# Unpacking the source side's edge records as they lie for one stage of a graph kernel, and ordering them for another

## The diff under test

`unpack` gets a flag for records of five fields, from which it rebuilds the other node with two more passes of VectorE (the node's high bits are the low five bits of field 2). The program calls it for the source's records too, between `bucket_edges` and `order_tiles`, and writes a plan of its own, `by_source_plain`. The backward attention stage reads this plan instead of the first two words of `by_source`. `order_tiles` itself is not touched.

```diff
-def unpack(nc, tag, quads, order):
-    F = 3
+def unpack(nc, tag, quads, order, numbered):
+    F = 5 if numbered else 3
...
+        a_i, b_i = sb("a_i", [P, NG, QS], I32), sb("b_i", [P, NG, QS], I32)
...
+        s_whole, s_low = sem("whole_number"), sem("low_bits")
...
                 dve.wait_ge(s_in, 16)
-                nc.vector.scalar_tensor_tensor(node[:, :, :], raw[:, :, 1, :], 128.0, raw[:, :, 2, :], ALU.mult, ALU.add
-                                               ).then_inc(s_node, 1)
+                if numbered:
+                    nc.vector.tensor_copy(a_i[:, :, :], raw[:, :, 2, :]).then_inc(s_whole, 1)
+                    dve.wait_ge(s_whole, 1)
+                    nc.vector.tensor_scalar(b_i[:, :, :], a_i[:, :, :], 31, None, ALU.bitwise_and).then_inc(s_low, 1)
+                    dve.wait_ge(s_low, 1)
+                    nc.vector.scalar_tensor_tensor(node[:, :, :], b_i[:, :, :], 256.0, raw[:, :, 1, :], ALU.mult, ALU.add
+                                                   ).then_inc(s_node, 1)
+                else:
+                    nc.vector.scalar_tensor_tensor(node[:, :, :], raw[:, :, 1, :], 128.0, raw[:, :, 2, :], ALU.mult, ALU.add
+                                                   ).then_inc(s_node, 1)
...
+        by_source_plain = nc.dram_tensor("by_source_plain", (P, 2, NT), I32).ap()
         by_source = nc.dram_tensor("by_source", (P, 5, NT), I32).ap()
...
         bucket_edges(nc, const, "t_", a["dst"], a["src"], target_quads, target_groups, False)
-        unpack(nc, "ut_", target_quads, by_target)
+        unpack(nc, "ut_", target_quads, by_target, False)
         bucket_edges(nc, const, "s_", a["src"], a["dst"], source_quads, source_groups, True)
+        unpack(nc, "us_", source_quads, by_source_plain, True)
         order_tiles(nc, const, "os_", source_quads, by_source)
...
-            gat_edges(nc, const, "e0b_", by_source, source_groups, tables[1], ed, shift, acc)
+            gat_edges(nc, const, "e0b_", by_source_plain, source_groups, tables[1], ed, shift, acc)
```

## What the kernel has to compute

```python
_o = jnp.argsort(dst, stable=True)
src, dst = src[_o], dst[_o]

# layer 0: two graph attentions, one along the edges and one against them
def _gat_conv(x, W, a_src, a_dst, b, src, dst):
    h = (x @ W).reshape(n, H, C_OUT)
    e_src = jnp.sum(h * a_src[None], -1)
    e_dst = jnp.sum(h * a_dst[None], -1)
    e = jax.nn.leaky_relu(e_src[src] + e_dst[dst], SLOPE)
    m = jax.ops.segment_max(e, dst, num_segments=n)
    ex = jnp.exp(e - m[dst])
    denom = jax.ops.segment_sum(ex, dst, num_segments=n)
    att = ex / denom[dst]
    msg = h[src] * att[:, :, None]
    return jax.ops.segment_sum(msg, dst, num_segments=n).reshape(n, H * C_OUT) + b
out_fwd = _gat_conv(x, W1, a_src1, a_dst1, b1, src, dst)       # sums by dst
out_bwd = _gat_conv(x, W2, a_src2, a_dst2, b2, dst, src)       # sums by src
# layer 1: sums of neighbours by dst; layer 2: one more attention by dst
# layer 3: attention of queries over edge features, softmax and sums by src
```

## The kernel as it stood

| what | us |
|---|---|
| time before, median of 3 | 18713.24 |
| lowest and highest of the 3 | 18664.58 and 18730.6 |
| the profiled execution's own time | 18678.59 |
| its span, first to last instruction | 18676.9 |
| VectorE (DVE) busy | 12350.6 (66%) |
| TensorE (PE) busy | 12586.5 (67%) |
| GpSimd (POOL) busy | 10240.5 (55%) |
| mean granted TensorE clock (1 is full speed) | 0.803 |

### Its profile

The page is one execution under the profiler, slowest core; times in us unless marked ns, Lnnn a source line. Parts: engine busy times, 40 slices in busy tenths (PEclk is TensorE's granted clock), DMA queues, the critical chain, the costliest instruction groups (busy, mean ns, idle before and its releaser), DMA issues. The chain is left out here.

```text
span 18676.9 us, 357130 instructions
## 1 busy us (share of the span) xinstructions
PE 12586.5 (67%) x89676; PEld 11774.4 (63%) x89677; DVE 12350.6 (66%) x40180; ACT 7630.6 (41%) x23224; POOL 10240.5 (55%) x10138
## 2 busy tenths in 40 slices
PE   0211358677777677777677776477777768888887
PEld 0111137577777577777667766367777757777776
DVE  8979977588888588888711111268888745555554
ACT  0000136355555355555444443045555524444442
POOL 1643630366666366666467776356666635555553
PEclk8555666698998788888899998588888868888876
DMA  0000000211111422222477776322212422222223
GB/s 7 1 17 1 2 6 0 56 48 47 48 47 47 39 49 48 47 48 47 44 231 242 242 244 195 29 53 48 48 48 48 45 49 76 77 76 76 76 74 53
DMA packets 569423, 1251.07 MB, mean 67 GB/s; under 512 B 197214, under 2 KB 232372, under 8 KB 567348
## 3 DMA queue, kind: packets, MB, share of 16 engines
q0 software_dynamic: 353280, 764.27, 19.8%
q1 hardware_dynamic: 215220, 478.93, 7.4%
HBM read 994.07 MB, written 248.40 MB: 67 GB/s over the span
## 5 line engine op out<-in xcount | busy, mean ns | idle before, releaser
L823 POOL DMA_INDIRECT e0f_rows<-table,e0f_idx x1856 | 1821.9, 982 | 1851.1 <-ACT e0f_idx L838 953.4
L1821 POOL DMA_INDIRECT e_rows<-kv_rows,e_idx x1856 | 1833.8, 988 | 1689.1 <-PE e_sum_ps L1947 880.0
L823 POOL DMA_INDIRECT e_rows<-table,e_idx x1856 | 1802.8, 971 | 1254.2 <-issue 568.6
L823 POOL DMA_INDIRECT e0b_rows<-table,e0b_idx x1856 | 1827.7, 985 | 1118.7 <-issue 547.9
L1436 POOL DMA_INDIRECT e_rows<-h_rows,e_idx x1856 | 1806.8, 973 | 888.4 <-issue 539.8
L1538 DVE TENSOR_TENSOR gat_acc<-gat_acc,e_sum_ps 128x128 f32 x464 | 133.4, 288 | 1749.7 <-PE e_sum_ps L1505 1741.5
L942 DVE CUSTOM_DVE_ANT_0 e0f_junk<-e0f_es_ps,e0f_far 128x512 bf16<-128x512 f32 x1856 | 1204.2, 685 | 129.6 <-ACT e0f_far L853 62.2
L942 DVE CUSTOM_DVE_ANT_0 e_junk<-e_es_ps,e_far 128x512 bf16<-128x512 f32 x1856 | 1204.1, 685 | 114.0 <-ACT e_far L853 57.2
L942 DVE CUSTOM_DVE_ANT_0 e0b_junk<-e0b_es_ps,e0b_far 128x512 bf16<-128x512 f32 x1856 | 1204.2, 685 | 113.3 <-PE e0b_es_ps L898 64.0
L913 PE MATMUL e0f_sum_ps<-e0f_rows,e0f_hot 128*128 128x132 f32 x3712 | 612.5, 314 | 665.0 <-DVE e0f_rows L981 664.6
L913 PE MATMUL e0b_sum_ps<-e0b_rows,e0b_hot 128*128 128x132 f32 x3712 | 634.7, 322 | 597.0 <-DVE e0b_rows L981 596.5
(11 more groups left out here) (528 smaller groups left out, 35770.2 us busy)
## 6 DMA issues: line engine op xcount, KB each, us to landing
kv_rows<-e_both SPq DMA_DIRECT2D x403, 528.0 KB
e_raw<-in_edge_attr SPq DMA_DIRECT2D x403, 256.0 KB
e_raw<-in_edge_attr_n SPq DMA_DIRECT2D x403, 256.0 KB
e0f_rows<-table,e0f_idx POOLq DMA_INDIRECT x1856
e0b_rows<-table,e0b_idx POOLq DMA_INDIRECT x1856
e_rows<-h_rows,e_idx POOLq DMA_INDIRECT x1856
e_rows<-table,e_idx POOLq DMA_INDIRECT x1856
e_rows<-kv_rows,e_idx POOLq DMA_INDIRECT x1856
```

Source lines behind the costliest of these rows:

```text
L823: nc.gpsimd.indirect_dma_start(rows[:, r, j, :], None, table[:, :], bass.IndirectOffsetOnAxis(ap=idx[:, r, j:j + 1], axis=0)).then_inc(s_r ...
L1821: nc.gpsimd.indirect_dma_start(rows[:, r, j, :], None, kv[:, :], bass.IndirectOffsetOnAxis(ap=idx[:, r, j:j + 1], axis=0)).then_inc(s_rows ...
```

## Timing with the edit

The kernel now needs 0.64% more time.

The changed kernel takes 18824.81 us (median of 5 runs, 18819.89 to 18855.7), against 18713.24 us before: a ratio of 1.0064 with a 95% interval of 1.0051 to 1.0076. It is slower by 112 us, five times the price of the phase that was added.

What follows compares the result with a forecast made beforehand. The prediction took source unpacking to be bound by an unoverlapped chain of load, VectorE passes, store and semaphore clearing. It added 22 us for the phase and 2 for edge order to 18713: 18737 us, range 18695 to 18785.

Steps and rivals of the forecast that it cites:

- The price of the new phase: Added unpacking between bucketing and ordering of source records: 17.4 + 1.8 + 2.2 + 0.3 = 21.7 us, all on the path.
- The order of the edges: Backward attention stage reading unsorted records: brings nothing, costs at most 8 us, taken as 2.
- the one that closed the sum: Whole kernel: 18713 + 22 + 2 = 18737 us, with nothing added for any other stage.
- The strongest way to a slower end: Backward attention stage: gathered rows land later, VectorE's 518 idle us grow by a quarter, 130 us, to 18865; slower-end chance 0.12.
- the direction: Whole kernel: a tenth of a per cent slower; chances 0.07 faster by over 0.3%, 0.81 within, 0.12 slower.

Runs made afterwards that it cites:

- the four with VectorE's code at 11: Changed kernel; changed with sorted plan put back, 18898.44 us; kernel before with a small stand-in phase, 18835.56 us; kernel before with VectorE alone moved by 11, 18886.39 us.
- the four with it at 0 or 256: Kernel before; it with TensorE and ScalarE moved by 4, 18711.82 us; changed kernel with VectorE alone moved to 256, 18688.93 us, or four engines, 18653.21 us.
- the 989 on four engines: Changed kernel plus idle waits on VectorE, TensorE, ScalarE and GpSimd, putting later code 256 instructions behind its old place on each: 18653.21 us against 18711.3, ratio 0.9971.

## Looking back

### Why the prediction was wrong

The prediction was 18737 us, a tenth of a per cent slower, within a range of 18695 to 18785; the kernel took 18824.81, a ratio of 1.0064 (1.0051 to 1.0076).

The main cause of the measured outcome is the place of VectorE's code. The new phase puts 11 instructions into VectorE's program, and everything behind lies 11 instructions further on. Eleven idle wait instructions on VectorE alone, put into the kernel before with no new phase, made it 18886.39 us against 18711.3 (1.0101, 1.0080 to 1.0122); 245 more of them in the changed kernel, which bring VectorE's later code to 256 instructions behind its old place, made it 18688.93 us against 18737.56 (0.9975, 0.9960 to 0.9989). The largest part of the loss is in the last attention stage, 3371.9 us before and 3510.2 after in the profiled executions; it was 3375.2 with VectorE's place put right. Of the eight kernels, the four with VectorE's code at 11 took 3478 to 3587 us for this stage, the four with it at 0 or 256 3356 to 3385.

Point by point:

- The price of the new phase was put at 21.7 us from the other side's unpacking, its longer load and two more passes of VectorE. It measured 21.9. This term was right, and all of it lies on the path.
- The order of the edges was said to bring nothing to the backward stage and to cost at most 8 us. Its own effect was small: the stage took 2781.3 us on the plain plan, and 2788.2 with the sorted plan put back in an otherwise unchanged program. But the stage was 23 us shorter than in the kernel before (2804.6 us), where 2 more had been forecast, and this came with the move of VectorE's code too: with it moved by 11 alone the stage took 2784.3 us on the sorted plan.
- The step that failed is the one that closed the sum: that what is left, with the same instructions on the same data, takes the time that it took, so that the new phase and the backward stage are all there is to add. This term was put at nothing, and no reason was given. The forward stage, which the diff doesn't touch, became 22 us longer, layer 2's stage 28 us, and the last stage 138 us. VectorE's place accounts for the first and the last; layer 2's stage was only 6 us longer with VectorE moved by 11 alone (2800.8 us for 2795.2), so most of its 28 us has no cause that was shown.
- The strongest way to a slower end was said to be that gathered rows land later in the backward stage, at 130 us more. The time went that way, 40 us short of the 18865 us named, but for another reason: that stage became shorter, and with the sorted plan put back the kernel was still slower than before (18898.44 us, 1.0094, 1.0062 to 1.0125). The kernel did become slower, as forecast, but some 90 of the 112 us come from what the forecast put at nothing: that part of the direction was luck.

How the place comes to cost that much is shown in part. VectorE's loop in the last stage has a few waits that no other engine ends, and these move with the place: in front of the operation that bounds the new maximum they were 224 of at most 0.3 us before, 273 of up to 1.2 us after, 288 of up to 1.2 us with VectorE moved by 11 alone, and 224 of at most 0.3 us again with it put right. An operation beside them, which updates the running shift, took 0.33 us or more 40 times in the changed kernel, instead of the usual 0.17; before it did so 3 times, and once with the place put right. Directly all this costs little: the waits together with those for the operation ahead of them grew from 262.2 to 269.5 us, and the slower operation from 80.8 to 89.0, while the stage lost 138. The rest goes with the clock. The stage lives between TensorE's two clock levels, 0.50 and 1.00, and turns of its loop at a mean clock of 0.87 last 54.7 us, at 0.79 58.0 us, at 0.72 61.5 us, with the same work on VectorE. Before, 37 of 54 turns ran at 0.82 or more, in the changed kernel none, with VectorE put right 32; the mean over the stage fell from 0.80 to 0.75 and came back to 0.80. That the moved waits are what shifts the matmuls against the clock's changes of level is argued from this, since no run moved the waits in another way. The clock changes level within every turn (means of 0.63 to 0.87), and it is not a DMA that holds TensorE up there: in this stage it waits for VectorE (311.0 us in all before, at most 2.0 at once) and ScalarE (274.6, at most 0.8). What raises and lowers the clock, no run shows.

The forward stage lost its 22 us in another way. Its granted clock was no lower (0.90 for 0.89), and TensorE was 45 us less busy. VectorE's waits there that nothing in the profile ends grew from 244 to 331 us, and were 353 with VectorE moved by 11 alone; that they are what the stage lost is not shown.

That a move by 256 would take the loss away rested on the author's estimate that the place of a loop within the blocks in which instructions are brought in is what counts. The blocks are in the traces: packets of 8.2 and 16 KB on two queues, of which the 245 instructions more on VectorE alone brought 2 more of 8.2 KB (887 for 885), and the 989 on four engines 6 more and one of 16 KB. By the rough estimate of 124 instructions to a packet of 8.2 KB, 256 are about two such packets, or one of 16 KB. That the place within them is the cause, no run shows. The last stage fits it, as its waits at 256 are those at 0 (224 of at most 0.3 us). The forward stage fits in its length only (2810.6 us for 2812.4): the waits of VectorE that nothing ends came to 173 us there, not to the 244 of before. Whether a smaller step would do as well was not tried: 0, 11 and 256 are the moves that were run. It is no matter of loading code during the last stage: the two DMA queues of the instructions moved 4 packets each in the bulk of it, before (15250 to 18500 us) and after (15290 to 18650 us). In the bulk of the forward stage one of them moved 281 packets before and 282 after, the other 4 in both. That is about five to each of the 56 turns of that loop, so there loading code may be part of what the place costs; no run shows whether it is.

What stays open: with VectorE put right the changed kernel is faster than before by about 49 us (18737.56 less 18688.93), although it carries the 21.9 us of the phase. The backward stage and layer 2's stage were each some 25 us shorter than before (2776.9 for 2804.6, and 2770.3 for 2795.2). Layer 2's reads the destination's plan, which nobody changed, so the order of the edges can't be the reason there, and need not be one in the backward stage; a move by 256 is not neutral for those loops, it seems, and no run took that apart. Nor is the size of the loss settled: at the same place of VectorE the last stage took 3478 to 3587 us, in one execution each, and longest where VectorE alone was moved.

### What to carry to other kernels

A change that adds instructions moves all code behind it, and in a loop whose clock changes from pass to pass (0.76 to 0.87 in the four shown) that alone can be worth a per cent: 11 wait instructions of VectorE cost 1.0% here. Before a small difference is put down to what a change does, put as many idle instructions where it stands, or bring the streams back to a round distance, and see what is left; a round distance is not neutral for every loop, as two stages here show (2776.9 us for 2804.6, and 2770.3 for 2795.2). And read every stage behind the change, first those that are untouched: at equal matmul counts, a longer busy TensorE beside a lower granted clock names the loss in one row (2940.36 us for 2751.15 on 17632 matmuls, at 0.75 for 0.80).

### What the hardware showed that was not expected

- Eleven wait instructions on one engine, executed once while it idled, changed a stage some 14 ms later by 215 us (3371.9 to 3587.1 us, in one execution each, the second the slowest of four), at a granted clock of 0.73 instead of 0.80.
- TensorE and ScalarE moved by 4 instructions each changed little: 1.0014 (1.0001 to 1.0026), and a last stage of 3385.2 us.
- 245 idle wait instructions on VectorE made the changed kernel faster by 0.7%: 18688.93 us against the 18824.81 without them, measured at different times, each beside the kernel before (0.9975 and 1.0064).
